# Slot table of a mixture of experts built from bf16 one-hots, with values split into exact parts

## What was changed

The two one-hot arrays become bf16. A token's number is held as two bf16 values (position in the tile plus one, and the tile's base), its weight as three that add up to it, so that `col_hot` has five value planes and one plane of hits; the plane of ones as a value of its own is gone. The table has 160 columns where it had 96, and after the product the parts are added up. The weight's division and its split into parts move from `find_slots` (behind the wait for places) to `choose` (ahead of it). New constants are made by GpSimd at the start. ScalarE's wait for the table takes two counts, since the weights are added up behind the token numbers.

```diff
+    VALUES = 5
...
-        iota_row = sb("iota_row", [P, P])
+        iota_row = sb("iota_row", [P, E])
+        iota_row16 = sb("iota_row16", [P, P], BF16)
+        slot_value = sb("slot_value", [P, B, VALUES, 2, NT], BF16)
...
+        slot16 = sb("slot16", [P, 2, TILES], BF16)
-        column = sb("column", [P, 2, TILES])
+        column16 = sb("column16", [P, 2, TILES], BF16)
-        row_hot = [nc.alloc_sbuf_tensor_at(f"row_hot{r}", [P, 2, NT, P], F32, offset=at)
+        row_hot = [nc.alloc_sbuf_tensor_at(f"row_hot{r}", [P, 2, NT, P], BF16, offset=at)
-        col_hot = [nc.alloc_sbuf_tensor_at(f"col_hot{r}", [P, 3, 2, NT, COLS], F32, offset=at)
+        col_hot = [nc.alloc_sbuf_tensor_at(f"col_hot{r}", [P, VALUES + 1, 2, NT, COLS], BF16, offset=at)
-        table = sb("table", [P, 3, COLS])
+        table = nc.alloc_sbuf_tensor_at("table", [P, VALUES, COLS], F32, offset=ctx_base + 4 * TILES * 8 * 4)
...
-                        last = nc.tensor.matmul(dst[:, 0:3 * COLS], row_hot[b % 2][:, k, j, :],
-                                                col_hot[b % 2][:, :, k, j, :], start=(b == k == j == 0),
+                        last = nc.tensor.matmul(dst[:, 0:VALUES * COLS], row_hot[b % 2][:, k, j, :],
+                                                col_hot[b % 2][:, 0:VALUES, k, j, :], start=(b == k == j == 0),
...
-                    act.wait_ge(table_ready, 1)
+                    act.wait_ge(table_ready, 2)
-                                         scale=table[:, 1, bass.ds(HALVES * (2 * i + r) + a, 1)]).then_inc(y_copied, 1)
+                                         scale=table[:, 2, bass.ds(HALVES * (2 * i + r) + a, 1)]).then_inc(y_copied, 1)
...
-                nc.vector.tensor_tensor(total[:, at], weight[:, 0, at], weight[:, 1, at], ALU.add)
+                chained(nc.vector.tensor_tensor(total[:, at], weight[:, 0, at], weight[:, 1, at], ALU.add))
+                chained(nc.vector.reciprocal(total[:, at], total[:, at]))
+                chained(nc.vector.tensor_tensor(weight[:, :, at], weight[:, :, at],
+                                                total[:, at].unsqueeze(1).to_broadcast([P, 2, n]), ALU.mult))
+                rest = weight[:, :, at].rearrange("p k (b j) -> p b k j", j=NT)
+                part = [slot_value[:, lo // NT:hi // NT, v, :, :] for v in range(2, VALUES)]
+                chained(nc.vector.tensor_copy(part[0], rest))
+                chained(nc.vector.tensor_tensor(rest, rest, part[0], ALU.subtract))
+                chained(nc.vector.tensor_copy(part[1], rest))
+                nc.vector.tensor_tensor(part[2], rest, part[1], ALU.subtract)
...
-                nc.vector.reciprocal(total[:, at], total[:, at])
-                nc.vector.tensor_tensor(weight[:, :, at], weight[:, :, at],
-                                        total[:, at].unsqueeze(1).to_broadcast([P, 2, n]), ALU.mult)
-                nc.vector.scalar_tensor_tensor(out=column[:, :, at], in0=choice[:, :, at], scalar=float(HALVES),
+                nc.vector.scalar_tensor_tensor(out=column16[:, :, at], in0=choice[:, :, at], scalar=float(HALVES),
-                chained(nc.vector.scalar_tensor_tensor(out=slot[:, :, at], in0=upper_half[:, :, at], scalar=-float(P),
+                chained(nc.vector.scalar_tensor_tensor(out=slot16[:, :, at], in0=upper_half[:, :, at], scalar=-float(P),
...
-                                        iota_row[:, :].unsqueeze(1).unsqueeze(1).to_broadcast([P, 2, NT, P]),
-                                        slot[:, :, at].unsqueeze(3).to_broadcast([P, 2, NT, P]), ALU.is_equal)
+                                        iota_row16[:, :].unsqueeze(1).unsqueeze(1).to_broadcast([P, 2, NT, P]),
+                                        slot16[:, :, at].unsqueeze(3).to_broadcast([P, 2, NT, P]), ALU.is_equal)
-                chained(nc.vector.tensor_tensor(cols[:, 2], iota_row[:, 0:COLS].unsqueeze(1).unsqueeze(1).to_broadcast(each),
-                                                column[:, :, at].unsqueeze(3).to_broadcast(each), ALU.is_equal))
-                nc.vector.tensor_tensor(cols[:, 0], cols[:, 2],
-                                        token_id[:, at].unsqueeze(1).unsqueeze(3).to_broadcast(each), ALU.mult)
-                chained(nc.vector.tensor_tensor(cols[:, 1], cols[:, 2],
-                                                weight[:, :, at].unsqueeze(3).to_broadcast(each), ALU.mult))
+                hit, values = cols[:, VALUES], slot_value[:, b].rearrange("p v k j -> p v (k j)")
+                chained(nc.vector.tensor_tensor(hit, iota_row16[:, 0:COLS].unsqueeze(1).unsqueeze(1).to_broadcast(each),
+                                                column16[:, :, at].unsqueeze(3).to_broadcast(each), ALU.is_equal))
+                every = [P, VALUES, 2 * NT, COLS]
+                chained(nc.vector.tensor_tensor(cols[:, 0:VALUES].rearrange("p v k j c -> p v (k j) c"),
+                                                hit.rearrange("p k j c -> p (k j) c").unsqueeze(1).to_broadcast(every),
+                                                values.unsqueeze(3).to_broadcast(every), ALU.mult))
...
-                chained(nc.vector.tensor_copy(table[:, :, :], src[:, 0:3 * COLS].rearrange("p (v c) -> p v c", v=3)))
+                chained(nc.vector.tensor_copy(table[:, :, :],
+                                              src[:, 0:VALUES * COLS].rearrange("p (v c) -> p v c", v=VALUES)))
-                chained(nc.vector.tensor_scalar(table[:, 2, :], table[:, 2, :], -1.0, 1.0, ALU.mult, ALU.add))
-                chained(nc.vector.tensor_tensor(spare_tab[:, :], spare_tab[:, :], table[:, 2, :], ALU.mult))
+                nc.vector.scalar_tensor_tensor(out=spare_tab[:, :], in0=table[:, 0, :], scalar=0.5,
+                                               in1=spare_tab[:, :], op0=ALU.is_lt, op1=ALU.mult)
+                chained(nc.vector.scalar_tensor_tensor(out=table[:, 0, :], in0=table[:, 0, :], scalar=-1.0,
+                                                       in1=table[:, 1, :], op0=ALU.add, op1=ALU.add))
+                chained(nc.vector.tensor_tensor(table[:, 3, :], table[:, 3, :], table[:, 4, :], ALU.add))
+                nc.vector.tensor_tensor(table[:, 2, :], table[:, 2, :], table[:, 3, :], ALU.add).then_inc(table_ready, 1)
-                chained(nc.vector.tensor_copy(spare_tab[:, :].rearrange("p (e h) -> p e h", h=HALVES),
-                                              src[:, 0:E].unsqueeze(2).to_broadcast([P, E, HALVES])))
+                chained(nc.vector.tensor_scalar(spare_tab[:, :].rearrange("p (e h) -> p e h", h=HALVES),
+                                                src[:, 0:E].unsqueeze(2).to_broadcast([P, E, HALVES]), 1.0, None,
+                                                ALU.add))
...
-            nc.gpsimd.iota(iota_row[:, :], pattern=[[1, P]], base=0, channel_multiplier=0,
+            nc.gpsimd.iota(iota_row[:, :], pattern=[[1, E]], base=0, channel_multiplier=0,
+            nc.gpsimd.iota(iota_row16[:, :], pattern=[[1, P]], base=0, channel_multiplier=0,
+                           allow_small_or_imprecise_dtypes=True)
+            for b in range(B):
+                nc.gpsimd.iota(slot_value[:, b, 0, :, :], pattern=[[0, 2 * NT]], base=1, channel_multiplier=1,
+                               allow_small_or_imprecise_dtypes=True)
+                nc.gpsimd.iota(slot_value[:, b, 1, :, :], pattern=[[0, 2], [P, NT]], base=N * b, channel_multiplier=0,
+                               allow_small_or_imprecise_dtypes=True)
```

## The computation

```python
def ffn(x, gate_w, gate_b, W1, W3, W2, Ws1, Ws3, Ws2):   # T = 2048 tokens, D = 512, E = 16, K = 2, CAP = 256
    logits = xt @ gate_w.T
    scores = sqrt(softplus(logits))
    _, idx = top_k(scores + gate_b, K)
    w = take_along_axis(scores, idx, axis=1)
    w = w / sum(w, axis=1, keepdims=True)
    e = idx.reshape(-1)
    onehot = one_hot(e, E)
    pos = sum(onehot * (cumsum(onehot, axis=0) - 1), axis=1)
    valid = pos < CAP
    buf = zeros((E, CAP, D)).at[e, where(valid, pos, 0)].add(where(valid[:, None], repeat(xt, K, axis=0), 0))
    h = silu(einsum('ecd,eid->eci', buf, W1)) * einsum('ecd,eid->eci', buf, W3)
    out = einsum('eci,edi->ecd', h, W2)
    y = (out[e, pos] * (w.reshape(-1) * valid)[:, None]).reshape(T, K, D).sum(axis=1)
    shared = (silu(xt @ Ws1.T) * (xt @ Ws3.T)) @ Ws2.T
    return y + shared

x = x + xattn(ctx, layernorm(x))      # sparse top-k adjacency, 4 batches of 512 x 512
x = x + ffn(layernorm(x), ...)
```

## Baseline

| what | value |
|---|---|
| median of 3 runs | 452.98 us (451.89 to 453.52) |
| profiled execution, its own time | 453.4 us |
| profiled execution, span | 451.7 us |
| PE busy | 394.1 us (87%) |
| DVE busy | 302.3 us (67%) |
| ACT busy | 294.2 us (65%) |
| POOL busy | 192.7 us (43%) |
| granted TensorE clock, mean | 0.918 |

### Its profile

The page is one execution under the profiler, slowest core; times in us unless marked ns, Lnnn a source line. Parts: engine busy times, 40 slices in busy tenths (PEclk is TensorE's granted clock), DMA queues, the critical chain, the costliest instruction groups (busy, mean ns, idle before and its releaser), DMA issues.

```text
span 451.7 us, 7773 instructions
## 1 busy us (share of the span) xinstructions
PE 394.1 (87%) x2612; PEld 337.7 (75%) x2612; DVE 302.3 (67%) x727; ACT 294.2 (65%) x567; POOL 192.7 (43%) x197
## 2 busy tenths in 40 slices
PE   4754277997964799999999999999999999999991
PEld 2211047896952479999989999999999999999990
DVE  0399777998994694697425776767766766767630
ACT  3687886375699356454347777777787777777731
POOL 2144112633504641323572655545566555454322
PEclk9955685996995699999999999999999999999997
DMA  5280075061300376021396889889988989889533
GB/s 189 69 321 0 1 284 188 3 201 33 48 0 3 52 273 141 1 35 17 58 313 150 225 245 272 254 243 262 274 217 244 262 239 269 254 238 277 113 48 46
DMA packets 28811, 71.87 MB, mean 159 GB/s; under 512 B 3344, under 2 KB 3600, under 8 KB 28784
## 3 DMA queue, kind: packets, MB, share of 16 engines
q1 hardware_dynamic: 19440, 50.58, 33.7%
q0 software_dynamic: 9344, 20.98, 23.0%
HBM read 50.57 MB, written 20.97 MB: 158 GB/s over the span
## 4 chain that ended last, share of the span: by engine, by line
PE 71%; ACT 11%; DVE 7%; POOL 4%; issue 3%; DMA 1%; POOLq 0%; ACTq 0%; SPq 0%; DVEq 0%
PE gu_bank L475 12%; PE gu_bank L477 11%; PE gu_bank L476 11%; PE y_bank L475 7%; PE y_bank L477 7%; PE y_bank L476 7%; PE bank_t L464 4%; ACT signs L826 4%; PE bank_t L448 3%; ACT signs L837 2%; PE gu_bank L572 2%; PE bank_t L528 2%; DVE x_sb L1311 1%; PE bank_t L456 1%; DVE bn L1304 1%
## 5 line engine op out<-in xcount | busy, mean ns | idle before, releaser
L475 PE MATMUL gu_bank<-xT_hi,w_hi 128*128 128x256 f32 (+2 forms) x512 | 144.1, 281 | 2.6 <-DVE xT_lo L1422 2.6
L477 PE MATMUL gu_bank<-xT_hi,w_lo 128*128 128x256 f32 (+2 forms) x512 | 142.9, 279 | 0.0
L476 PE MATMUL gu_bank<-xT_lo,w_hi 128*128 128x256 f32 (+2 forms) x512 | 142.8, 279 | 0.0
L1655 POOL DMA_INDIRECT out<-y_sb,slot_token x32 | 68.6, 2143 | 86.3 <-ACT y_sb L1036 81.5
L475 PEld LDWEIGHTS gu_bank<-xT_hi,w_hi 128*128 128x128 f32 (+2 forms) x512 | 95.6, 187 | 3.8 <-issue 3.0
L1436 DVE TENSOR_TENSOR w_lo<-w_raw,w_hi 128x1408 fp32r<-128x1408 f32 (+1 forms) x64 | 76.6, 1217 | 29.7 <-ACT w_hi L801 29.7
L476 PEld LDWEIGHTS gu_bank<-xT_lo,w_hi 128*128 128x128 f32 (+2 forms) x512 | 95.7, 187 | 0.9
L477 PEld LDWEIGHTS gu_bank<-xT_hi,w_lo 128*128 128x128 f32 (+2 forms) x512 | 95.7, 187 | 0.0
L801 ACT ACTIVATE w_hi<-w_raw 128x1408 fp32r<-128x1408 f32 (+4 forms) x80 | 70.7, 922 | 1.3 <-DMA w_raw<-in_W2T 0.9
L475 PE MATMUL y_bank<-w_hi,hidden_hi 96*128 96x512 f32 (+1 forms) x144 | 59.8, 415 | 2.3 <-POOL hidden_lo L1617 2.3
L477 PE MATMUL y_bank<-w_hi,hidden_lo 96*128 96x512 f32 (+1 forms) x144 | 57.8, 401 | 0.0
(11 more groups left out here) (194 smaller groups left out, 682.4 us busy)
## 6 DMA issues: line engine op xcount, KB each, us to landing
w_raw<-in_W1T SPq DMA_DIRECT2D x16, 704.0 KB, 6.4
w_raw<-in_W3T SPq DMA_DIRECT2D x16, 704.0 KB, 6.9
w_raw<-in_W2T SPq DMA_DIRECT2D x16, 512.0 KB, 4.0
x_sb<-in_x SPq DMA_DIRECT2D x4, 1024.0 KB, 9.4
out<-x_sb SPq DMA_DIRECT2D x4, 1024.0 KB, 4.3
xn_rows<-xn SPq DMA_DIRECT2D x4, 1024.0 KB, 4.4
out<-y_sb POOLq DMA_DIRECT2D x8, 512.0 KB, 5.9
w_raw<-in_W2T SPq DMA_DIRECT2D x16, 192.0 KB, 4.2
```

The lines of the kernel that those rows point to most:

```text
L475: nc.tensor.matmul(dst, w[0], v[0], start=first, stop=False)
L476: nc.tensor.matmul(dst, w[0], v[1], start=False, stop=False)
L477: return nc.tensor.matmul(dst, w[1], v[0], start=False, stop=last)
L1655: nc.gpsimd.indirect_dma_start(out=out_rows[:, :], out_offset=bass.IndirectOffsetOnAxis(ap=slot_token[:, at:at + 1], axis=0), in_=y_sb[e % ...
```

## Forecast, written ahead of the run

TensorE was taken to set the pace where the change acts, with the table products on its chain: 453.0 - 4.1 (TensorE's saving that arrives) + 0.3 (VectorE) = 449.2 us, 8 times in 10 between 446.9 and 451.7 us.

## Measured

About level: a run takes 0.23% more time than it did.

The kernel became slower, by little: 453.50 us median against 452.44 us (20 runs of each), ratio 1.0023 with a 95% interval of 1.0012 to 1.0033. The prediction was 449.2 us, and its range ended at 451.7 us.

A forecast was written before the change was run, and what follows sets the result against it.

The forecast's parts named there:

- The saving on TensorE: Table products of four batches: about 7.1 us in f32 become 2.3 us in bf16, taking 4.8 us off TensorE.
- The third batch's one-hots then come about when TensorE wants them; I take 0.3 us off for that.: VectorE ahead of the table: third batch's one-hots nearly keep up with the earlier TensorE, costing 0.3 us of the gain.
- VectorE's idle time behind the places: VectorE idles 1.95 us ahead of the places' result; six moved operations shorten its work there, earlier places take 2.4 us away.
- 0.7 us a batch: VectorE's added cost for value planes: one product of 1,280 elements at 1.50 us replaces two of 256 at 0.84 us.
- unless bf16 runs faster: Proviso on VectorE's value planes: the added 0.7 us a batch holds unless bf16 products run faster.
- The gathers: GpSimd's gathers behind the table can use only about half the last batch's 1.2 us saving; 4.1 of 4.8 us counted.
- the sign of a late release: Group 7's second down product, 0.50 us instead of 0.23, is released late by GpSimd, which does the gathers first.
- Making the new constants: At the kernel's start: the new constants hide behind the first loads, with no cost in the sum.
- The way to a slower end that was named: VectorE's bf16 products slower than f32 delay places and late tables over 5 us, ending at 454.5 us; slower overall 0.06.

## Afterwards

### Why the prediction was wrong

The kernel became 1.06 us slower where 3.8 us of gain were forecast. The outcome has two causes, each shown by runs. The first, VectorE, stood in the sum with 0.3 us and used up nearly all of TensorE's saving; the second, the placement of tiles, was not in it.

- **The saving on TensorE was right.** Expected were 4.8 us off the table products. The four batches went from 7.1 us to 4 x 0.57 = 2.3 us.
- **The step that failed: "The third batch's one-hots then come about when TensorE wants them; I take 0.3 us off for that."** The prediction expected VectorE to keep up with a TensorE that came 2.4 us earlier to the second half's places, and charged 0.3 us for it. What happened in its place is that TensorE waited for VectorE. VectorE's busy time from 184 to 219 us rose from 26.85 to 32.75 us, 5.9 us more, and its 1.95 us of idle time waiting for the second half's places and 5.7 us waiting for the table went down to none and 0.6 us. TensorE, busy in all of these 35 us before, was busy in 32.30 after: it waited 1.9 us for the second half's mask and 0.8 us for ScalarE. Of the 4.8 us saved, 0.7 us arrived at the first expert. With the change at unmoved addresses the kernel took 452.49 us, ratio 1.0005 (0.9990 to 1.0019): no gain that can be measured. That VectorE is the reason is shown by taking 2.7 us of its work, the spare-token comparisons of the second half, out of both kernels: the kernel before gained nothing (ratio 0.9996, 0.9978 to 1.0014), the change at unmoved addresses gained (0.9966, 0.9949 to 0.9983); with the weight in one part too, so that VectorE is relieved further and the table is narrower, the kernel took 447.59 us.
- **Where the room was.** The prediction weighed VectorE's idle time behind the places, but TensorE waited ahead of them, for the mask (the marks of the chosen experts, from which TensorE sums the places). In the kernel before the mask was ready 2.5 us before TensorE came to it, and TensorE's own saving takes 2.4 us of that. Counted from the start of the first half's `choice`, the mask was ready 35.4 us later in the kernel before and 39.2 us later after, 3.8 us more: 0.6 us came from the first half's places, 1.2 us from the work between them and the last one-hot product, chiefly the one-hots of two batches, which the prediction had priced at 0.7 us a batch but not set against the mask, and 2.0 us from that one-hot product itself, which ran beside GpSimd.
- **What was mis-sized in it.** The bare durations were right: a value product of 1,280 elements takes 1.49 us, as estimated from 0.42 us for 256 and 1.23 us for 1,024. But two things were left out. The sizes of a quiet VectorE do not hold beside GpSimd: the four value products took 6.80 us in all where the eight of before, some of them stretched too, took 4.95 us, one of the four row one-hots took 2.47 us in place of 1.23, and the second half's mask waited for a one-hot product of 2.93 us that takes 0.42 us in the first half. And the operations moved ahead of the first half's places (2.7 us with the split) delayed that half's transposes as well, by 0.6 us up to the places.
- **bf16 made VectorE no faster.** This had been left open ("unless bf16 runs faster"). The row one-hot takes 1.22 us in both types where it runs undisturbed. The Trainium skill, "VectorE: DVE Perf Modes", section "Mode 2×_1P — pack two bf16 into one 32-bit read", asks for a step of one between neighbouring elements; here the second operand repeats one value over a row, and the trace agrees with the page in that 1,024 bf16 elements cost what 1,024 f32 elements did.
- **The gathers were not the limit.** The forecast took 0.7 us off because gathers and GpSimd were thought to hold back part of the saving. The saving never got that far in the change; with the weight in one part and the second half's spare comparisons left out, the stage up to the first expert shrank by 4.7 us. The piece of group 7's second down product that the forecast took as the sign of a late release was 0.49 us there and 0.50 us in the kernel before, against 0.23 us for its neighbours, so what is held back at that place is some 0.3 us.
- **Making the new constants was free, as expected:** they ended at 3.6 us, ahead of the first transposes.
- **The cause that was not thought of: placement.** The new constants lie in front of almost all tiles and push the expert weights and the rows up by 128 bytes. With that alone done to the kernel before it took 453.73 us against 452.38, ratio 1.0034 (1.0015 to 1.0053); with only the hidden values moved by 256 bytes it took 452.22 us (0.9983 to 1.0010). The expert loop takes 191.6 to 192.2 us in the eight profiled kernels with weights and rows in the old place and 192.6 to 192.9 us in the three with them moved; the down products start 0.234 us apart in place of 0.230 to 0.231 us. In the change itself the loop takes 192.62 us, with its tiles put back 192.07 us, and in the kernel before 191.81 us, so placement is 0.55 of its 0.8 us. The change that is measured, 1.06 us slower, is this loss on top of a saving that VectorE had used up.
- **The way to a slower end that was named** was bf16 products slower than f32 by over 5 us on VectorE. VectorE was busy for 5.9 us more, but with bf16 one-hots as fast as f32 ones: through more elements, more operations and the stretching beside GpSimd; and without the placement that ended even.

Left open: which operand (weights, rows, or another of the tiles that moved with them) makes the 128 bytes matter, and by what mechanism; one run moved them all. The rest of the loop's loss, 0.3 us with the tiles put back, is not explained: it appears in all three kernels with five value planes at the old addresses (192.07 to 192.15 us) and in neither of the two with three (191.61 and 191.63 us). Nor was GpSimd's work taken away to measure its share in VectorE's long operations; the traces only show them side by side.

### What to carry to other kernels

When work goes off the engine that sets the pace, add up what the next engine does ahead of each point where the two meet. The room there, 2.5 us at the mask here, has to cover both the time by which the first engine now comes earlier (2.4 us here) and every operation that is added. Moving the next engine's operations about only moves the wait: with 2.7 us of comparisons moved behind the mask, TensorE's waits came to 3.5 us where they had been 3.2 us, and the stage grew by 1.9 us, most of it at a lower granted clock. Price VectorE's operations as they run beside GpSimd, not alone. And put new constants where they move no other tile, or measure the move by itself: here 128 bytes alone made the kernel before 1.35 us slower, more than the change gained.

### What was not expected of the hardware

- TensorE's f32 products can depend on where the tiles lie: with weights, rows and what lies between them 128 bytes higher, 512-column products start 0.2341 us apart in place of 0.2303 us, with the granted clock at 1.00 in both and no wait in the trace.
- VectorE's products of two SBUF operands stretch while GpSimd runs its own: 0.42 us became 2.93 us in the change, and in the change without the second half's spare comparisons the same product took 0.42 us ahead of GpSimd's stretch and `picked`, two instructions on, 2.82 us within it. GpSimd's stretch too: a hidden product of 0.73 us took 2.06 us beside VectorE's one-hots. The Trainium skill, "SBUF — State Buffer", section "SBUF: two separate sides", tells of a port pair that VectorE and GpSimd share and of which the one that comes second waits for the whole instruction. The trace agrees in part: the one-hot of 2.93 us ends 0.28 us after GpSimd's last product, but four products of GpSimd ended within it, so it outlasted several instructions and not one.
- TensorE's clock can fall behind a pause: in the change with the comparisons behind the mask it waited 1.58 us and then ran 32 products of one column, and from 210 to 214 us the clock was granted at 0.57, with a stretch at 0.50, the level of 1.2 GHz. In the change itself a wait of 1.94 us, with wider products behind it, left the clock at 1.00, and the 32 narrow products, without such a pause, did so too. No run here tells which of the two brought it down.
